# The row maximum of the first mixer's softmax: from a subtraction on GpSimd to a bias in ScalarE's exponential

## The chip, the cores and the metric

The program runs on one core of a Trainium2 chip. The time is device time in microseconds (us) from the start to the end of one execution. The engines have their own instruction streams and wait for each other through semaphores: PE (TensorE, matrix products), DVE (VectorE), ACT (ScalarE), POOL (GpSimd) and SP, which issues the transfers. PEld is PE's loading of weights.

## The reference

Four layers work on x of shape (4, 96, 32, 32). Each has a mixer and then a mixture of four expert networks, and both are added to x. Only the first mixer is touched here. It is attention in windows of 8 by 8 positions, 12 heads of 8 channels, with a bias for relative positions:

```python
qkv = xw @ w_qkv.T + b_qkv
qkv = qkv.reshape(-1, L, 3, h, d).transpose(2, 0, 3, 1, 4)
q, k, v = (qkv[0], qkv[1], qkv[2])
attn = jnp.einsum('nhld,nhmd->nhlm', q, k) * scale
bias = bias_table[rel_idx.reshape(-1)].reshape(L, L, h).transpose(2, 0, 1)
attn = jax.nn.softmax(attn + bias[None], axis=-1)
out = jnp.einsum('nhlm,nhmd->nlhd', attn, v).reshape(-1, L, Cc)
out = out @ w_proj.T + b_proj
```

L is 64 (one window), h is 12, d is 8. The softmax takes the largest score of each row and head away before the exponential. There are 64 windows in all.

## The kernel before

The first mixer works through 8 chunks of 512 positions, that is 8 windows each. A chunk c has four pairs p of windows, 32 pairs in all. A pair's scores fill 128 partitions (two windows of 64 queries) by 768 columns (12 heads of 64 keys). The bodies of chunks 0, 1, 6 and 7 are written out, chunks 2 to 5 are two passes of a loop, and every engine's program is an order written out by hand; what stands later in an engine's program waits for what stands ahead of it.

For one pair the steps are:
1. `l0_scores` on PE (L849, L850) makes the scores in PSUM. It needs the masked keys and the low parts of the queries.
2. `l0_softmax` on DVE (L970, L973) scales the scores, adds the bias into the tile `sbuf_s` (two buffers, by p modulo 2; in the profile its name is arena), and takes each head's maximum into `rsum`. The prediction calls the four of a chunk S0 to S3; S0 of a chunk runs at the end of the chunk before.
3. `l0_subtract` on POOL (L980) takes the maximum away.
4. `l0_exp_scalar` on ACT (L1120) makes the exponential of all 768 columns in one instruction.
5. `l0_turn` on PE (L859) transposes, `l0_take_turned` on ACT (L1126) copies the result to SBUF, `l0_values` on PE (L870) multiplies with the values, `l0_average` on DVE (L993, L1000) divides by the sum of the row.

Between the pairs of chunk c stand the products for chunk c + 1. `l0_k_tensor` on PE (L798 to L800) makes the keys in three groups of four heads, in two banks of PSUM: group 2 uses the bank of group 0 and so waits for DVE's low part of group 0. ACT copies each group as its high part (`l0_take_k`, L1108), DVE makes the low part (`l0_k_low`, L1018), POOL masks it by head (`l0_mask_keys`, L1204). The products for the values (`l0_v_tensor`, L823) use the bank of group 1 and wait for the low part of that group; DVE copies them (`l0_take_values`, L1012). The queries follow in the same way, also in three groups (L798 to L800; ACT L1115, DVE L1027). For chunk c + 2, DVE normalises the rows (`norm_stats`, `norm_rstd`, L415 to L430 and L389 to L400), PE transposes them (L471), ACT copies them (`l0_take_chunk`, L1099, L1101), POOL makes their low part (`l0_split_chunk`, L1210), and the keys of that chunk need it. Chunks 6 and 7 normalise nothing ahead.

The programs in one chunk, with what the steps of the prediction need:
- DVE: S1, normalisation, S2, average of pair 3 of the chunk before, three low parts of K, values, S3, average 0, two low parts of Q, the rest of the normalisation, third low part of Q, average 1, S0 of the next chunk, update of x, average 2.
- ACT: turned 0, exponential 1, a result, three K copies, turned 1, exponential 2, a result, two Q copies, turned 2, exponential 3, third Q copy, a result, an update, turned 3, exponential 0 of the next chunk, a result, the chunk after next.
- PE: turn 0, scores 2, values 3 of the chunk before, K, V, turn 1, scores 3, values 0, two groups of Q, turn 2, values 1, third group of Q, projection, scores 0 of the next chunk, turn 3, scores 1 of the next chunk, values 2, transposes of the chunk after next.

Of the kernel before, what the change touches and what calls it, by code (L numbers as in the profile page):

```python
# [19 lines left out]
ALU = mybir.AluOpType  # L20
ACT = mybir.ActivationFunctionType
AX = mybir.AxisListType
# [62 lines left out]
def metaformer_kernel(nc, d, out):  # L85
    ctx = ExitStack()
    with ctx:
# [3 lines left out]
        def sem(name):  # L91
            return ctx.enter_context(nc.semaphore(name))
# [153 lines left out]
        class s:  # L246
# [64 lines left out]
            l0_kst = sem("l0_kst")  # L311
            l0_s_ready = sem("l0_s_ready")
            l0_s_used = sem("l0_s_used")
            l0_sub = sem("l0_sub")
            l0_exp = sem("l0_exp")
            l0_pt_ready = sem("l0_pt_ready")
            l0_pt_evac = sem("l0_pt_evac")
# [644 lines left out]
        def l0_softmax(dve, c, p):  # L962

            i = 4 * c + p
            dve.wait_ge(s.l0_s_ready, i + 1)
            need(dve, s.l0_pt_ready, i - 1)
            z = sbuf_s[:, p % 2, :]
            z3 = z.rearrange("q (h m) -> q h m", m=WL)
            sc = PS[:, 2:4, :].rearrange("q a b -> q (a b)")[:, 0:NH * WL]
            dve.scalar_tensor_tensor(out=z, in0=sc, scalar=SCALE, in1=bias.rearrange("q h m -> q (h m)"),  # L970
                                     op0=ALU.mult, op1=ALU.add).then_inc(s.l0_s_used, 1)
            dve.wait_ge(s.l0_s_used, i + 1)
            dve.tensor_reduce(rsum[:, p % 2, :], z3, AX.X, ALU.max).then_inc(s.l0_soft, 1)  # L973

        def l0_subtract(pool, c, p):

            i = 4 * c + p
            pool.wait_ge(s.l0_soft, i + 1)
            z3 = sbuf_s[:, p % 2, :].rearrange("q (h m) -> q h m", m=WL)
            pool.tensor_tensor(z3, z3, rsum[:, p % 2, :].unsqueeze(2).to_broadcast((P, NH, WL)), ALU.subtract  # L980
                               ).then_inc(s.l0_sub, 1)

        def l0_average(dve, c, p):

# [45 lines left out]
        def l0_vector(dve):  # L1030
            def body(b, first, last):
                for j in range(2):
                    c, tail, more, ahead = 2 * b + j, not (first and j == 0), not (last and j), not last
                    st = Steps(dve, s.prep_steps, PREP_STEPS, c + 2)
                    l0_softmax(dve, c, 1)
                    if last and j:
                        ffn_first_low(dve, 0)
                    if ahead:
                        norm_stats(st, c + 2, c + 2)
                        norm_rstd(st, 1e-6)  # L1040
                    l0_softmax(dve, c, 2)
                    if tail:
                        l0_average(dve, c - 1, 3)
                    if more:
                        for g in range(NG):
                            l0_k_low(dve, c + 1, g)
                        l0_take_values(dve, c + 1, 1 - j)
                    else:
                        late = Steps(dve, s.late_steps, 0, 0)
                        late_taps(late)  # L1050
                    l0_softmax(dve, c, 3)
                    l0_average(dve, c, 0)
                    if more:
                        l0_q_low(dve, c + 1, 0)
                        l0_q_low(dve, c + 1, 1)
                    else:
                        late_splits(late)
                    if ahead:
                        for part in range(2):
                            norm_apply(st, c + 2, c + 2, j, part)  # L1060
                        st.close()
                    if more:
                        l0_q_low(dve, c + 1, 2)
                    l0_average(dve, c, 1)
                    if more:
                        l0_softmax(dve, c + 1, 0)
                    if tail:
                        add_update(dve, c - 1, c - 1, TR)
                    if last and not j:
                        ffn_first_norm(dve, 0)  # L1070
                    l0_average(dve, c, 2)
# [44 lines left out]

        def l0_exp_scalar(act, c, p):
            i = 4 * c + p
            act.wait_ge(s.l0_sub, i + 1)
            act.activation(sbuf_s[:, p % 2, :], sbuf_s[:, p % 2, :], ACT.Exp).then_inc(s.l0_exp, 1)  # L1120

        def l0_take_turned(act, c, p):
            i = 4 * c + p
# [88 lines left out]
        def l0_pool(pool):  # L1212
            def body(b, first, last):
                for j in range(2):
                    c, more, ahead = 2 * b + j, not (last and j), not last
                    l0_subtract(pool, c, 2)
                    if more:
                        for g in range(NG):
                            l0_mask_keys(pool, c + 1, 1 - j, g)
                    l0_subtract(pool, c, 3)  # L1220
                    if more:
                        l0_subtract(pool, c + 1, 0)
                        l0_subtract(pool, c + 1, 1)
                    if ahead:
                        l0_split_chunk(pool, c + 2, j)

# [2 lines left out]
                l0_mask_keys(pool, 0, 0, g)  # L1229
            l0_split_chunk(pool, 1, 1)  # L1230
            split_low(pool, 0)
            l0_subtract(pool, 0, 0)
            l0_subtract(pool, 0, 1)
            body(0, True, False)
            with pool.Fori(1, B - 1) as b:
                body(b, False, False)
# [949 lines left out]
```

## Time and profile before

| | |
|---|---|
| time, median of 3 runs | 1468.78 us (1466.56 to 1476.24) |
| the profiled execution | 1468.95 us, span 1467.2 us |
| mean granted TensorE clock | 0.834 of full speed |
| busy: PE, DVE, ACT, POOL | 1142.9, 1119.5, 802.5, 221.1 us |
| first mixer, from the first softmax | 76 us to about 310 us |

Times in the rows count from the start of the span. Busy time is the time in which an engine worked on an instruction; a PE that is busy is not a PE at its peak. In rows of the order of time, the bracket at the end says how long the engine had been idle before the instruction, and what ended that wait.

### The profile page before, as it was taken

The numbers are of one execution on the slowest core, as the hardware profiler recorded it, in microseconds if no ns is written. First come the engines' busy times: TensorE is split into PE (matmuls) and PEld (weight loads), VectorE is DVE, ScalarE is ACT, GpSimd is POOL, SyncE is SP. The second block draws the span as 40 slices with busy tenths as digits, with TensorE's granted clock in tenths as the row PEclk, the third lists the DMA queues.
The fourth block names the chain that finished last, engine by engine and source line by source line (L and its number), as shares of the span: only waits on it lengthen the run. The fifth ranks groups of instructions, "written<-read, shape, count | busy, mean of one in ns | idle before, by whom it ended". The sixth has DMA issues, their size and how long they took to land.

```text
span 1467.2 us, 18540 instructions
## 1 busy us (share of the span) xinstructions
PE 1142.9 (78%) x5466; PEld 850.4 (58%) x5466; DVE 1119.5 (76%) x3278; ACT 802.5 (55%) x1319; POOL 221.1 (15%) x146
## 2 busy tenths in 40 slices
PE   4678788788999656999988899997263545299998
PEld 2377778776777444677766667774132322167776
DVE  6576776758788675888854678877999999878775
ACT  0233343437888413788851478887143333268887
POOL 3343443410000100000010000004131406000000
PEclk9777786859999855999999999998565656589999
DMA  4210000000000100000010000000000000000000
GB/s 99 11 33 1 1 0 0 1 1 1 1 1 1 33 1 1 1 0 1 1 33 1 1 1 1 1 1 1 0 1 0 0 1 0 0 1 12 11 7 17
DMA packets 15194, 10.16 MB, mean 7 GB/s; under 512 B 12267, under 2 KB 13852, under 8 KB 15108
## 3 DMA queue, kind: packets, MB, share of 16 engines
q1 hardware_dynamic: 15108, 9.12, 3.1%
q8 instruction: 41, 0.67, 0.2%
q14 instruction: 45, 0.37, 0.1%
HBM read 7.15 MB, written 1.57 MB: 6 GB/s over the span
## 4 chain that ended last, share of the span: by engine, by line
PE 43%; DVE 32%; issue 16%; ACT 6%; POOL 2%; DVEq 0%; DMA 0%; ACTq 0%; POOLq 0%; SPq 0%
PE PS L490 5%; PE PS L492 4%; PE PS L491 4%; PE PS L1386 4%; PE PS L1389 4%; PE PS L1387 4%; DVE arena_r L1375 3%; PE PS L1349 3%; DVE stage L440 2%; ACT PS L1365 2%; PE PS L471 2%; PE PS L870 1%; DVE T L1403 1%; ACT oc L1335 1%; DVE stats L415 1%
## 5 line engine op out<-in xcount | busy, mean ns | idle before, releaser
L1375 DVE TENSOR_TENSOR arena_r<-PS,arena_r 128x512 fp32r<-128x512 f32 x384 | 259.4, 686 | 92.9 <-ACT arena_r L1370 89.6
L1365 ACT ACTIVATE PS<-PS,b 128x512 f32<-128x512 f32 x384 | 252.7, 658 | 106.1 <-PE PS L492 96.6
L1370 ACT ACTIVATE arena_r<-PS 128x512 fp32r<-128x512 f32 x384 | 229.3, 597 | 12.2
L1386 PE MATMUL PS<-arena_r,w2h 128*96 128x512 f32 x384 | 153.4, 399 | 0.0
L1389 PE MATMUL PS<-arena_r,w2h 128*96 128x512 f32 x384 | 151.9, 395 | 0.0
L1387 PE MATMUL PS<-arena_r,w2l 128*96 128x512 f32 x384 | 151.7, 395 | 0.0
L1403 DVE SCALAR_TENSOR_TENSOR T<-PS,gout,T 128x96 f32<-128x96 f32 x480 | 118.7, 310 | 36.2 <-PE PS L1349 34.9
L596 POOL TENSOR_TENSOR w1l<-arena,w1h 96x1536 fp32r<-96x1536 f32 x4 | 13.7, 3436 | 682.8 <-ACT w2h L590 682.8
L471 PE MATMUL PS<-ident,stage 128*96 128x128 f32 x256 | 50.0, 330 | 62.1 <-DVE stage L440 41.2
L490 PE MATMUL PS<-xh,w1h 96*128 96x512 f32 x192 | 86.1, 448 | 15.1 <-DVE arena_r L1375 15.1
L1335 ACT ACTIVATE oc<-PS,b 96x512 f32<-96x512 f32 x128 | 86.4, 675 | 8.1 <-PE PS L1389 8.1
L490 PE MATMUL PS<-arena_r,w1h 96*128 96x512 f32 x192 | 82.0, 427 | 8.1 <-DVE arena_r L1375 8.1
L479 PE MATMUL PS<-ident,oc 96*128 96x96 f32 x128 | 23.4, 325 | 78.0 <-DVE T L485 47.6
L440 DVE TENSOR_SCALAR stage<-T,meanvar,nwt 128x96 f32<-128x96 f32 (+1 forms) x256 | 78.1, 367 | 3.0 <-DVE stage L440 1.4
L1387 PEld LDWEIGHTS PS<-arena_r,w2l 128*96 128x96 f32 x384 | 63.2, 164 | 27.3
L1349 PEld LDWEIGHTS PS<-ident,oc 96*128 96x128 f32 x512 | 48.5, 140 | 52.2 <-ACT oc L1335 48.9
L492 PE MATMUL PS<-xl,w1h 96*128 96x512 f32 x192 | 78.5, 409 | 0.0
L491 PE MATMUL PS<-xh,w1l 96*128 96x512 f32 x192 | 78.5, 409 | 0.0
L1389 PEld LDWEIGHTS PS<-arena_r,w2h 128*96 128x96 f32 x384 | 62.3, 162 | 27.6
L492 PE MATMUL PS<-arena_r,w1h 96*128 96x512 f32 x192 | 75.8, 395 | 0.0
L1349 PE MATMUL PS<-ident,oc 96*128 96x96 f32 x512 | 69.2, 258 | 8.2 <-ACT oc L1335 5.3
L491 PE MATMUL PS<-arena_r,w1l 96*128 96x512 f32 x192 | 75.1, 391 | 0.0
(299 smaller groups left out, 2665.5 us busy)
## 6 DMA issues: line engine op xcount, KB each, us to landing
arena<-in_L_ffn_w_dram SPq DMA_DIRECT2D x8, 576.0 KB, 5.6
arena<-in_x_dram SPq DMA_DIRECT2D x4, 384.0 KB, 5.5
out_dram<-arena SPq DMA_DIRECT2D x8, 192.0 KB, 2.0
arena<-arena SPq DMA_DIRECT2D x24, 16.0 KB, 2.9
arena<-in_L_conv_conv_w_dram SPq DMA_DIRECT2D x1, 324.0 KB, 3.1
arena<-in_L_conv_w_qkv_dram SPq DMA_DIRECT2D x1, 108.0 KB
w1raw<-in_L_conv_w_qkv_dram SPq DMA_DIRECT2D x1, 108.0 KB, 2.4
arena<-in_L_ffn_b_dram SPq DMA_DIRECT2D x4, 6.0 KB
```

The lines of the kernel that those rows point to most:

```text
L440: ins = dve.tensor_scalar(stage[:, slot, t:t + 1, :], tile(c, t), meanvar[:, first + t, 0:1], nwt[:, 1, first + t:first + t + 1], ALU.subt ...
L490: pe.matmul(o, wh, ah, start=True, stop=False)
L491: pe.matmul(o, wl, ah, start=False, stop=False)
L492: return pe.matmul(o, wh, al, start=False, stop=True)
L1349: ins = pe.transpose(PS[:, YT, t * C:(t + 1) * C], oc[:, e % 2, t * P:(t + 1) * P], ident[0:C, 0:C])
L1365: act.activation(PS[:, k % 3, :], PS[:, k % 3, :], ACT.Gelu, bias=b1[:, l, k:k + 1]).then_inc(s.gelu_done, 1)
L1370: act.activation(hidh[:, k % (DEPTH + 1), :], PS[:, k % 3, :], ACT.Copy).then_inc(s.hi_done, 1)
L1375: engine.tensor_tensor(hidl[:, kk, :], PS[:, k % 3, :], hidh[:, kk, :].bitcast(F32), ALU.subtract).then_inc(s.lo_done, 1)
L1386: pe.matmul(o, w2h[:, k, :], hidh[:, kk, :], start=(j == 0), stop=False)
L1387: pe.matmul(o, w2l[:, k, :], hidh[:, kk, :], start=False, stop=False)
L1389: pe.matmul(o, w2h[:, k, :], hidl[:, kk, :], start=False, stop=(j == KPE - 1)).then_inc(s.w2_done, 1)
L1403: ins = dve.scalar_tensor_tensor(out=hstage[:, 0, t:t + 1, :] if leaves else tile(c, t), in0=PS[:, YT:YT + 1, t * C:(t + 1) * C], scalar=g ...
```

## The change

The scores are now stored with their sign turned: the first instruction of `l0_softmax` makes minus the scaled score minus the bias, and the second takes the minimum, which is minus the maximum. `l0_exp_scalar` makes, for each of the 12 heads, one exponential of 64 columns of minus the stored value plus the minimum as bias (a column of `rsum`, one number per partition), and waits for DVE itself. `l0_subtract` and its semaphore are gone, and POOL's program keeps the masks and the low parts of the chunks. In DVE's program the three low parts of K, which stood together behind S2 and an average, are placed one ahead of S2, one behind S2 and one behind the average.

```diff
-            dve.scalar_tensor_tensor(out=z, in0=sc, scalar=SCALE, in1=bias.rearrange("q h m -> q (h m)"),
-                                     op0=ALU.mult, op1=ALU.add).then_inc(s.l0_s_used, 1)
+            dve.scalar_tensor_tensor(out=z, in0=sc, scalar=-SCALE, in1=bias.rearrange("q h m -> q (h m)"),
+                                     op0=ALU.mult, op1=ALU.subtract).then_inc(s.l0_s_used, 1)
             dve.wait_ge(s.l0_s_used, i + 1)
-            dve.tensor_reduce(rsum[:, p % 2, :], z3, AX.X, ALU.max).then_inc(s.l0_soft, 1)
-
-        def l0_subtract(pool, c, p):
-
-            i = 4 * c + p
-            pool.wait_ge(s.l0_soft, i + 1)
-            z3 = sbuf_s[:, p % 2, :].rearrange("q (h m) -> q h m", m=WL)
-            pool.tensor_tensor(z3, z3, rsum[:, p % 2, :].unsqueeze(2).to_broadcast((P, NH, WL)), ALU.subtract
-                               ).then_inc(s.l0_sub, 1)
+            dve.tensor_reduce(rsum[:, p % 2, :], z3, AX.X, ALU.min).then_inc(s.l0_soft, 1)
...
+                    if more:
+                        l0_k_low(dve, c + 1, 0)
                     l0_softmax(dve, c, 2)
+                    if more:
+                        l0_k_low(dve, c + 1, 1)
                     if tail:
                         l0_average(dve, c - 1, 3)
                     if more:
-                        for g in range(NG):
-                            l0_k_low(dve, c + 1, g)
+                        l0_k_low(dve, c + 1, 2)
                         l0_take_values(dve, c + 1, 1 - j)
...
         def l0_exp_scalar(act, c, p):
             i = 4 * c + p
-            act.wait_ge(s.l0_sub, i + 1)
-            act.activation(sbuf_s[:, p % 2, :], sbuf_s[:, p % 2, :], ACT.Exp).then_inc(s.l0_exp, 1)
+            act.wait_ge(s.l0_soft, i + 1)
+            for h in range(NH):
+                z = sbuf_s[:, p % 2, h * WL:(h + 1) * WL]
+                ins = act.activation(z, z, ACT.Exp, scale=-1.0, bias=rsum[:, p % 2, h:h + 1])
+            ins.then_inc(s.l0_exp, 1)
...
                     c, more, ahead = 2 * b + j, not (last and j), not last
-                    l0_subtract(pool, c, 2)
                     if more:
                         for g in range(NG):
                             l0_mask_keys(pool, c + 1, 1 - j, g)
-                    l0_subtract(pool, c, 3)
-                    if more:
-                        l0_subtract(pool, c + 1, 0)
-                        l0_subtract(pool, c + 1, 1)
                     if ahead:
                         l0_split_chunk(pool, c + 2, j)
```

On DVE, in the body of chunk 1, from S2 to the copy of the values, before:

```order
L970 SCALAR_TENSOR_TENSOR arena<-PS,arena 128x768 [waits l0_pt_ready,l0_s_ready,prep_steps]
L973 TENSOR_REDUCE arena<-arena 128x12 [waits l0_s_used]
L993 RECIPROCAL arena<-PS 64x12 [waits l0_aot_ready,l0_pv_ready]
L993 RECIPROCAL arena<-PS 64x12
L1000 TENSOR_TENSOR arena<-PS,arena 64x96 [waits l0_aosteps]
L1000 TENSOR_TENSOR arena<-PS,arena 64x96
L1018 TENSOR_TENSOR arena_r<-PS,arena_r 64x256 [waits l0_qk_evac] x3
L1012 COPY arena<-PS 64x24x8 [waits l0_pv_ready,l0_v_ready]
```

The same place with the change, where L969 and L972 are S2 and L1009 is a low part of K (`l0_qk_evac` is ACT's copy of the group):

```order
L1009 TENSOR_TENSOR arena_r<-PS,arena_r 64x256 [waits l0_qk_evac,prep_steps]
L969 SCALAR_TENSOR_TENSOR arena<-PS,arena 128x768 [waits l0_pt_ready,l0_s_ready]
L972 TENSOR_REDUCE arena<-arena 128x12 [waits l0_s_used]
L1009 TENSOR_TENSOR arena_r<-PS,arena_r 64x256 [waits l0_qk_evac]
L984 RECIPROCAL arena<-PS 64x12 [waits l0_aot_ready,l0_pv_ready]
L984 RECIPROCAL arena<-PS 64x12
L991 TENSOR_TENSOR arena<-PS,arena 64x96 [waits l0_aosteps]
L991 TENSOR_TENSOR arena<-PS,arena 64x96
L1009 TENSOR_TENSOR arena_r<-PS,arena_r 64x256 [waits l0_qk_evac]
L1003 COPY arena<-PS 64x24x8 [waits l0_pv_ready,l0_v_ready]
```

S2 now stands behind a wait for ACT's copy of K group 0, and the low parts of groups 0 and 1 stand ahead of the average.

On ACT, in the body of chunk 0, from turned 0 to turned 1 (L1123), with the change; before, the two rows L1116 were one row, L1120, of 128x768 that waited for `l0_sub`:

```order
L1123 ACTIVATE arena<-PS 128x768 [waits l0_pv_ready,l0_pt_ready]
L1116 ACTIVATE arena<-arena 128x64 [waits l0_soft]
L1116 ACTIVATE arena<-arena 128x64 x11
L1135 ACTIVATE arena<-PS 96x2x8x8 [waits l0_aot_ready]
L1102 ACTIVATE arena_r<-PS 128x256 [waits l0_kst,l0_qk_ready]
L1102 ACTIVATE arena_r<-PS 128x256 [waits l0_qk_ready] x2
```

The order of ACT's steps is unchanged; the copies of K (L1102) still stand behind exponential 1.

## Rows read from the trace of the kernel before

**Rows 1.** Stretches S0 to S0, chunks 0 to 6: length; PE, PEld, DVE, ACT, POOL busy; PEclk.
```profile
76.04:100.76 24.72, 18.77 (x113) 18.08 (x114) 18.28 (x51) 8.58 (x14) 11.51 (x7) 0.71 0.19 39
100.76:134.51 33.75, 29.11 (x152) 27.26 (x151) 21.23 (x59) 12.08 (x23) 12.73 (x8) 0.65 0.00 1
134.51:164.31 29.80, 23.42 (x157) 21.74 (x156) 21.73 (x60) 11.87 (x23) 12.73 (x8) 0.80 0.00 1
164.31:192.71 28.40, 22.46 (x156) 20.78 (x155) 21.52 (x61) 11.86 (x23) 12.73 (x8) 0.82 0.01 1
192.71:220.36 27.65, 22.05 (x156) 20.51 (x155) 21.51 (x60) 12.09 (x23) 12.74 (x8) 0.88 0.00 0
220.36:254.30 33.94, 28.91 (x155) 27.14 (x154) 21.70 (x60) 11.97 (x23) 12.73 (x8) 0.67 0.00 0
254.30:277.17 22.87, 20.96 (x156) 19.73 (x155) 16.30 (x36) 12.09 (x23) 12.70 (x8) 0.90 0.00 1
```

**Rows 2.** Waits in the first mixer: us in total, times, longest.
```profile
ACT arena L1120 <- POOL arena L980: 30.1, 13, 12.0
PE PS L798 <- DVE arena_r L1018: 19.3, 7, 3.7
```

**Rows 3.** The subtraction's line: ns shortest, median, longest, first and last start.
```profile
L980 POOL TENSOR_TENSOR arena<-arena x32: 1470/1472/1474, 78.1 to 297.3; 128x768 f32<-128x768 f32 x32
```

**Rows 4.** ACT in order of time elsewhere: start, length (us), line, idle before.
```profile
349.90 0.67 ACT L1335 ACTIVATE oc<-PS,b 96x512 f32<-96x512 f32 x1
350.47 0.65 ACT L1365 ACTIVATE PS<-PS,b 128x512 f32<-128x512 f32 x1
...
354.62 0.59 ACT L1262 ACTIVATE arena_r<-PS 96x512 fp32r<-96x512 f32 x1
...
1008.61 2.01 ACT L1889 ACTIVATE arena<-arena 96x1024 f32<-96x1024 f32 x2 [0.18 <-DVE arena L1958]
```

**Rows 5.** ACT in order of time, chunk 4.
```profile
196.24 0.84 ACT L1120 ACTIVATE arena<-arena 128x768 f32<-128x768 f32 x1 [2.15 <-POOL arena L980]
...
199.78 0.81 ACT L1126 ACTIVATE arena<-PS 128x768 f32<-128x768 f32 x1 [0.16 <-PE PS L859]
...
203.29 0.38 ACT L1108 ACTIVATE arena_r<-PS 128x256 fp32r<-128x256 f32 x1 [0.53 <-PE PS L800]
...
211.57 0.81 ACT L1126 ACTIVATE arena<-PS 128x768 f32<-128x768 f32 x1 [2.46 <-PE PS L859]
...
215.76 0.81 ACT L1126 ACTIVATE arena<-PS 128x768 f32<-128x768 f32 x1
...
217.81 0.60 ACT L1115 ACTIVATE arena_r<-PS 128x512 fp32r<-128x512 f32 x1 [0.51 <-PE PS L800]
```

**Rows 6.** DVE and PE in order of time, chunk 4.
```profile
204.13 0.96 DVE L970 SCALAR_TENSOR_TENSOR arena<-PS,arena 128x768 f32<-128x768 f32 x1 [0.21 <-DVE nwt L400]
205.12 0.95 DVE L973 TENSOR_REDUCE arena<-arena 128x12 f32<-128x768 f32 x1
...
206.95 0.76 DVE L1018 TENSOR_TENSOR arena_r<-PS,arena_r 64x256 fp32r<-64x256 f32 x2
...
207.42 0.38 PE L798 MATMUL PS<-xh,arena_r 97*128 97x256 f32 x1 [3.55 <-DVE arena_r L1018]
...
208.49 1.86 PE L823 MATMUL PS<-arena 97*128 97x96 f32 x8
...
214.90 0.82 PE L859 MATMUL PS<-ident,arena 128*128 128x128 f32 x6
```

**Rows 7.** A line of the normalisation: ns shortest, median, longest.
```profile
L392 DVE TENSOR_SCALAR nwt<-nwt x9: 170/1191/1197, 24.1 to 281.8; 128x4 int32<-128x4 int32 x8, 128x8 int32<-128x8 int32 x1
```

**Rows 8.** ACT in chunks 0 and 6, and S2 of chunk 6, in order of time.
```profile
97.62 0.60 ACT L1115 ACTIVATE arena_r<-PS 128x512 fp32r<-128x512 f32 x1 [0.52 <-PE PS L800]
...
262.70 0.96 DVE L970 SCALAR_TENSOR_TENSOR arena<-PS,arena 128x768 f32<-128x768 f32 x1 [1.67 <-PE PS L850]
...
274.77 0.60 ACT L1115 ACTIVATE arena_r<-PS 128x512 fp32r<-128x512 f32 x1 [0.52 <-PE PS L800]
```

More of the change, by code:

```diff
@@ L313, in metaformer_kernel @@
             l0_s_used = sem("l0_s_used")
-            l0_sub = sem("l0_sub")
             l0_exp = sem("l0_exp")
@@ L1231, in l0_pool @@
             split_low(pool, 0)
-            l0_subtract(pool, 0, 0)
-            l0_subtract(pool, 0, 1)
             body(0, True, False)
```

## The prediction

> **What bounds the kernel now.** I read four views: the busy time by stretch, the waits of the first mixer, the order of time of one chunk on each engine, and the lengths of the lines that the change touches. The mixer has no engine that is always busy. From the first scores of one chunk to those of the next it takes 27.65 to 29.80 us in chunks 2 to 4, with DVE busy for 21.5 of them, PE 22, ACT 12, POOL 12.7 [rows 1]. So it is bound by a chain that runs through all engines, and what a step costs is what it adds to that chain. Chunks 1 and 5 took 33.75 and 33.94 us at a mean granted clock of 0.65 and 0.67 (the levels are 2.4 and 1.2 GHz), and chunk 6, which normalises nothing ahead, 22.87 [rows 1].
>
> POOL's subtraction takes 1.47 us in each of the 32 pairs [rows 3]. But the exponential waited for it in only 13 of 32, for 30.1 us, of which 12.0 is the first one of all, ahead of the mixer's bodies [rows 2]. In the others the stored scores had been ready, and the exponential waited for its turn in ACT's program, behind the turned scores of the pair before. The other long wait is PE's: the third group of K waits 19.3 us in 7 chunks for DVE's low part of K [rows 2], 3.55 us of it in chunk 4 [rows 6].
>
> **The price of twelve small exponentials.** No row shows a 64-column exponential with a bias. One of 768 columns takes 0.84 us [rows 5], two of 1024 in a row 2.01 [rows 4]. Successive instructions overlap: one with a bias that takes 0.67 us is followed by the next after 0.57, so by 0.10 [rows 4]. Hence one of 1024 takes (2.01 + 0.10) / 2 = 1.055, a column (1.055 - 0.84) / 256 = 0.00084, and 64 columns 0.25. A bias adds 0.67 - 0.59 = 0.08 at 512 columns [rows 4]. That makes 0.33 us for one and, less the overlap, one every 0.23: ACT is taken for 12 x 0.23 = 2.76 us (before 0.84 - 0.10 = 0.74), and the last ends 11 x 0.23 + 0.33 = 2.86 us after the first begins. The bounds: if a bias costs nothing in the pace, one every 0.15 (1.8 us); if such short ones do not overlap at all, one every 0.33 (4.0 us). I take 0.23, since it is put together from ACT's own rows with a bias and with SBUF on both sides.
>
> From minimum to last exponential this makes some 2.9 us, where 1.47 + 0.84 and two hand-overs made 2.4: the direct chain gains nothing. What remains is 2.0 us more of ACT in each pair, against an earlier K.
>
> **One chunk, step by step** (chunk 4, times as in the rows). (1) S0's reduction released POOL 1.5 us ahead of the exponential of 196.24 [rows 3, 5], so the new one starts at 194.7 and leaves ACT free at 197.46, where the old left it at 196.24 + 0.74 = 196.98: ACT's following steps come 0.5 later. (2) Turned 0 (199.78 before [rows 5]) comes at 200.3; exponential 1 then holds ACT from 201.0 to 203.75. Behind it stand a result (0.25) and the copy of K group 0, which waited for PE before and came at 203.29 [rows 5]: it now comes at 204.0 and ends at 204.4. DVE's low part of group 0 (0.4, half of 0.76 [rows 6]) must precede S2, which so starts at 204.85 instead of 204.13 [rows 6]: 0.7 later. (3) The gain: K group 2 runs beside S2, and V needs only the low part of group 1, ready behind S2 (0.96 + 0.95 [rows 6]) at 207.2. V starts at 207.25 instead of 208.49 [rows 6]: 1.2 earlier. (4) Turned 1 comes at 210.35 instead of 211.57 [rows 5], but exponential 2 then holds ACT until 213.8; PE's turn 2, at 214.90 before [rows 6], can go at 214.0, and the result and two copies of Q behind the exponential put turned 2 at 215.1 (before 215.76 [rows 5]). (5) Exponential 3 holds ACT from 215.8 to 218.55, and the third copy of Q stands behind it: 218.55 instead of 217.81 [rows 5]. DVE's low part of Q, the next scores and S0 hang on that copy. The chunk ends 0.75 later: the gain at V is eaten by two longer exponentials behind it.
>
> From S0 to that copy this makes 218.55 - 192.71 = 25.85 us, and from there to the next S0 2.55 as before (220.36 - 217.81 [rows 1, 5]): 28.4 for a chunk at a mixed clock. **Chunks 2 to 4**: 3 x 28.4 - (29.80 + 28.40 + 27.65) [rows 1] = -0.65 us. **Chunks 1 and 5**: at the low clock PE's own products from V on outlast the exponentials, so most of the 1.2 us at V stays: -2.4 for both. **Chunk 6**: no normalisation stands between S1 and S2, so nothing hides that S2 now waits for a copy behind exponential 1. S2 began at 262.70 [rows 8]; with ACT 0.5 late, exponential 1 at 262.6 to 265.35, result, copy and low part, it begins at 266.45. V comes 1.9 later, exponentials 2 and 3 add 2 us in all, and the third copy of Q moves from 274.77 [rows 8] to 278.85: +4.1. **Chunk 0**: the same with the first exponential 0.5 late; S2 waits 2 us, and the copy of 97.62 [rows 8] comes at 100.4: +2.8. **Chunk 7** has no K or Q behind its exponentials, and PE, at the low clock, reaches each turn no sooner: 0. Sum -0.65 - 2.4 + 4.1 + 2.8 = +3.9 us on the profiled 1468.95: **1473 us**. The median, 1468.78, differs by 0.2.
>
> At nothing I cost the turned sign and the minimum (same two instructions on the same shapes) and the earlier masks on POOL, which are needed only for the next scores; if POOL came too late there, S0 would show it. POOL's low part of the next chunk no longer queues behind a subtraction: DVE's L392 takes 0.17 us alone and 1.19 in most chunks [rows 7], in which POOL worked beside it. That could end the normalisation up to 1 us earlier, but S2 then waits for the copy of K just the same, so 0.
>
> The Trainium skill (SBUF — State Buffer, Who interferes with whom) says that such a DVE instruction and a GpSimd one exclude each other for the whole instruction; L392's two lengths agree. By that rule alone the change would give back up to 1 us in each of five chunks, 1468 instead of 1473; that is rival (d) below.
>
> The Trainium skill (ScalarE: Activation LUTs, Rules for kernel authors) budgets about 0.3 us for each activation with a bias pointer plus 0.83 ns an element, and speaks against twelve of them. An estimate from it is 12 x 0.35 = 4.2 us a pair, which is near the upper bound above and the second rival.
>
> **The rivals.** (a) *A cheap pace*, one every 0.15 us: two exponentials behind V give 1.9 us back, those ahead of S2 0.65, where the normalisation then ends last. -2.6 in chunks 2 to 4, -3.5 and -3.8 in 0 and 6, -1.6 in 1 and 5, together -18: 1455. For it: nothing depends from one head on the next. Against it: 0.57 us of pace at 512 columns holds the bias. (b) *No overlap*, one every 0.33: 1.2 us more in each of four exponentials, 4.8 us in chunks 0, 2 to 4 and 6 and 3.6 in 1 and 5, +31: 1504, slower. It decides from 0.27 us on, where the excess passes 1%. Against it: every pair in a row overlaps by 0.10 [rows 4]. (c) *The clock*. A chunk takes 28.4 us, or 33.85 - 1.2 = 32.6 where the clock stays low as in chunks 1 and 5 [rows 1]; each that changes sides is worth 4.2. PE's gaps move: the 3.55 us ahead of K group 2 [rows 6] shrinks, and gaps of some 2 us appear ahead of V and of the next scores. Three more low chunks give 1486, both old ones freed 1465. (d) *The normalisation, not ACT's copy, ends last ahead of S2*: without a subtraction in its way L392 falls from 1.19 to 0.17 [rows 7], and in chunks 1 to 5 the low part of K follows it up to 1 us earlier: -5, 1468. For it: the copy is only some 0.3 us behind the normalisation's old end (204.0 to 204.1). Against it: POOL still has the next chunk's low part to make just then, and a DVE that comes earlier meets the same copy.
>
> **How the numbers follow.** Forecast 0.55; (a) 0.06; (b) 0.07; (c) low 0.12, high 0.10; (d) 0.10. A measurement of this kernel can tell about 1% (14.7 us) from no change. Below 1454: most of (a) where it meets a better clock, 0.06. Above 1483.5: (b) and most of (c) low, 0.17. Within: 0.77. The range, 1459 to 1487, reaches from both low chunks freed at a pace of 0.21 to three more low ones, and leaves out (b) and the extreme of (a).
>
> **What would show it.** The 64-column lines on ACT: 0.33 us long, 0.23 apart. S0 to S0: 28.4 in a mixed chunk, 27 in chunk 6, 27.5 in chunk 0. K group 2 no longer waits 3.5 us; S2 waits for ACT's K copy in chunks 0 and 6. The forecast is wrong if the pace is outside 0.20 to 0.26, if the granted clock of the mixer shifts by more than two chunks, or if L392 stays at 1.19.

## The result, and the profile after

The changed kernel takes 1481.84 us (median of 11 runs, 1477.23 to 1485.69) against 1467.19 us of the kernel before (11 runs beside it): a ratio of 1.0092, interval 1.0072 to 1.0111. That is 14.65 us slower. The forecast was 1473 us, 3.9 us above the profiled 1468.95; the time lies in the range of 1459 to 1487, near its upper end.

The profiled execution took 1478.81 us with a span of 1477.1 (before 1467.2), 9.9 us more. All of it lies in the first mixer. From S0 of chunk 0 to S0 of chunk 7 it now takes 213.66 us instead of 201.13 [rows 1], 12.5 more; ahead of that it gained 1.1 us, behind it 1.5. The stretches from S0 to S0 after the change, to be held against [rows 1] (columns: stretch and length; PE, PEld, DVE, ACT, POOL busy with counts; PEclk; DMA share; GB/s):

```profile
74.90:106.79 31.89, 24.43 (x113) 23.38 (x114) 18.12 (x51) 16.86 (x58) 5.70 (x3) 0.55 0.15 31
106.79:135.12 28.33, 22.71 (x152) 21.02 (x151) 20.83 (x60) 19.54 (x67) 6.98 (x4) 0.85 0.00 1
135.12:165.78 30.66, 25.98 (x157) 24.43 (x156) 21.43 (x61) 20.03 (x67) 6.97 (x4) 0.72 0.00 1
165.78:196.55 30.77, 25.84 (x156) 24.30 (x155) 21.42 (x60) 20.03 (x67) 6.98 (x4) 0.72 0.01 2
196.55:227.30 30.75, 25.83 (x156) 24.28 (x155) 21.32 (x60) 20.04 (x67) 6.99 (x4) 0.72 0.00 0
227.30:258.02 30.72, 25.80 (x156) 24.25 (x155) 21.39 (x61) 19.99 (x67) 6.98 (x4) 0.72 0.00 0
258.02:288.56 30.54, 25.63 (x155) 24.12 (x154) 16.39 (x35) 20.02 (x67) 6.98 (x4) 0.72 0.00 1
```

Two things stand out. POOL is down from 12.7 to 7.0 us a chunk and ACT up from 12 to 20, as the diff says. And the irregular row of before, with two slow chunks at 0.65 and 0.67 and one fast one at 0.90 [rows 1], has become a pattern: five chunks in a row at a granted clock of 0.72 and 30.5 to 30.8 us each. Even chunk 6, which normalises nothing ahead, takes as long as the others.

The exponentials (line: ns shortest, median, longest; first and last start; form), and the line of the normalisation that [rows 7] showed:

```profile
L1116 ACT ACTIVATE arena<-arena x384: 331/336/350, 76.9 to 313.3; 128x64 f32<-128x64 f32 x192
L392 DVE TENSOR_SCALAR nwt<-nwt x8: 171/172/1220, 22.8 to 235.1; 128x4 int32<-128x4 int32 x8
```

One takes 0.336 us (forecast 0.33). The median of L392 is down from 1.19 us to 0.17, but what held it is not gone. In each of chunks 1 to 5 one instruction of the normalisation still takes 1.10 to 1.22 us: L429 in chunk 1, L391 in chunk 2, and L392 itself in chunks 3 to 5. Chunk 3 of the kernel before, then chunks 1 to 3 of the changed one (start, length, engine, line):

```profile
172.15 1.27 POOL L1210 TENSOR_TENSOR xl<-arena,xh 96x512 fp32r<-96x512 f32 x1
172.25 1.19 DVE L392 TENSOR_SCALAR nwt<-nwt 128x4 int32<-128x4 int32 x1
...
114.57 1.10 DVE L429 TENSOR_SCALAR nwt<-meanvar 128x4 f32<-128x4 f32 x1
142.79 1.19 DVE L391 TENSOR_SCALAR nwt<-nwt 128x4 int32<-128x4 int32 x1
173.50 1.28 POOL L1207 TENSOR_TENSOR xl<-arena,xh 96x512 fp32r<-96x512 f32 x1 [18.39 <-ACT xh L1095]
173.59 1.22 DVE L392 TENSOR_SCALAR nwt<-nwt 128x4 int32<-128x4 int32 x1
```

Beside it stands POOL's low part of the next chunk, before the change and after it, and not the subtraction; the DVE instruction ends as POOL's does (173.50 + 1.28 and 173.59 + 1.22).

One chunk in three stretches, chunk 3 (S0 to the transposes of the chunk after next, these to the end of S3's scores on PE, and from there to the next S0; same columns):

```profile
165.78:171.13 5.35, 3.21 (x29) 2.87 (x27) 4.30 (x8) 3.94 (x14) 0.00 (x0) 0.89 0.01 3
171.13:186.50 15.37, 14.58 (x67) 14.23 (x68) 10.51 (x35) 7.33 (x24) 6.98 (x4) 0.50 0.00 1
186.50:196.55 10.05, 8.04 (x62) 7.20 (x62) 6.61 (x17) 8.76 (x31) 0.00 (x0) 0.97 0.01 2
```

In the middle stretch PE runs at 0.50, the lower of its two levels (1.2 GHz), from beginning to end, and is busy for 14.58 of 15.37 us. The same stretch of chunks 2, 4, 5 and 6 takes 15.30 to 15.40 us, at 0.50 each time. Chunk 3 in order of time, on PE, ACT and DVE, and two rows of chunk 6 (start, length, engine, line; in brackets the idle time before and what ended it):

```profile
164.68 0.38 PE L848 MATMUL PS<-arena_r 128*128 128x256 f32 x1 [2.01 <-DVE arena_r L1018]
171.13 1.06 PE L470 MATMUL PS<-ident,stage 128*96 128x128 f32 x4 [1.99 <-ACT arena L1135]
174.29 2.96 ACT L1116 ACTIVATE arena<-arena 128x64 f32<-128x64 f32 x12
178.79 0.38 ACT L1102 ACTIVATE arena_r<-PS 128x256 fp32r<-128x256 f32 x1 [1.09 <-PE PS L799]
179.21 0.43 DVE L1009 TENSOR_TENSOR arena_r<-PS,arena_r 64x256 fp32r<-64x256 f32 x1 [2.44 <-ACT arena_r L1102]
179.66 0.96 DVE L969 SCALAR_TENSOR_TENSOR arena<-PS,arena 128x768 f32<-128x768 f32 x1
191.16 2.96 ACT L1116 ACTIVATE arena<-arena 128x64 f32<-128x64 f32 x12
194.02 0.58 ACT L1109 ACTIVATE arena_r<-PS 128x512 fp32r<-128x512 f32 x1
195.45 0.38 PE L848 MATMUL PS<-arena_r 128*128 128x256 f32 x1 [2.00 <-DVE arena_r L1018]
...
271.39 0.43 DVE L1009 TENSOR_TENSOR arena_r<-PS,arena_r 64x256 fp32r<-64x256 f32 x1 [7.06 <-ACT arena_r L1102]
271.85 0.96 DVE L969 SCALAR_TENSOR_TENSOR arena<-PS,arena 128x768 f32<-128x768 f32 x1
```

Twelve exponentials take 2.96 us, one every (2.96 - 0.336) / 11 = 0.24 us. Ahead of the first scores of these chunks PE now stands idle for 2.0 us, because the low part of the third Q copy is late (0.51 us ahead of those of chunks 3 to 5 before), and ahead of the chunk transposes for another 1.99 (0.60 to 1.39 before), because a result's copy stands behind exponential 0. Exponential 1 ends at 177.25; then ACT waits 1.09 us more for PE's product of K, which PE makes at the low clock. So S2 starts at 179.66, 13.9 us after S0, where the prediction had 12.1. In chunk 6 DVE waits 7.06 us for the copy of K.

### The profile page after: what moved, and what is told of

It reads as the page before. It is cut to its first block, busy times and chain, and to the rows that moved or that the text cites. A ratio compares the mean times of both kernels' runs of the same rounds, so it can differ in the third digit from the quotient of the medians.

```text
span 1477.1 us, 18846 instructions
## 1 busy us (share of the span) xinstructions
PE 1151.6 (78%) x5466; PEld 859.3 (58%) x5466; DVE 1114.2 (75%) x3278; ACT 867.2 (59%) x1671; POOL 174.6 (12%) x114
## 4 chain that ended last, share of the span: by engine, by line
PE 49%; DVE 30%; issue 10%; ACT 9%; DVEq 0%; DMA 0%; ACTq 0%; SPq 0%
PE PS L489 5%; PE PS L491 4%; PE PS L490 4%; PE PS L1376 4%; PE PS L1379 4%; PE PS L1377 4%; PE PS L1339 3%; DVE arena_r L1365 3%; ACT arena L1116 3%; PE PS L869 3%; DVE stage L439 2%; ACT PS L1355 2%; PE PS L470 2%; PE PS L858 2%; ACT oc L1325 1%
## 5 line engine op out<-in xcount | busy, mean ns | idle before, releaser
L1116 ACT ACTIVATE arena<-arena 128x64 f32<-128x64 f32 x384 | 94.9, 336 | 14.8 <-DVE arena L972 14.8
L489 PE MATMUL PS<-xh,w1h 96*128 96x512 f32 x192 | 86.2, 449 | 15.3 <-DVE arena_r L1365 15.3
L478 PE MATMUL PS<-ident,oc 96*128 96x96 f32 x128 | 22.9, 319 | 78.1 <-DVE T L484 47.7
L470 PEld LDWEIGHTS PS<-ident,stage 128*96 128x96 f32 x256 | 33.3, 154 | 75.6 <-DVE stage L439 45.4
```

The source lines that it names most:

```text
L470: ins = pe.transpose(PS[0:C, bank, t * P:(t + 1) * P], stage[:, slot, t, :], ident[:, :])
L489: pe.matmul(o, wh, ah, start=True, stop=False)
L1116: ins = act.activation(z, z, ACT.Exp, scale=-1.0, bias=rsum[:, p % 2, h:h + 1])
```

## The experiments

Four theories stood against each other. A: ACT is held 2 us longer a pair, and what stands behind the exponentials is late. B: the gap ahead of the chunk transposes lets the clock fall, and K and V are then made at the low clock. C and D split theory A by pairs: C says that exponentials 0 and 1 cost (ahead of the transposes and of K), D that 2 and 3 cost (ahead of the Q copies).

**One part alone: the places of K's low parts.** The kernel before, its subtraction and its one exponential kept; only the diff's part on `l0_k_low` done.

> Only the new places of the low parts of K; the maximum is still subtracted on POOL and one exponential of 768 columns follows. Chain theory (A: the longer hold of ACT by the twelve exponentials is what costs): the 1.2 us at V come through in chunks 1 to 5, S2 of chunk 6 waits 2 to 3 us for the copy of K, so 1461 to 1466. Clock theory (B: the changed gaps of PE put the K and V products of every chunk at the low clock): the gap of 1.4 us ahead of the transposed chunk stays as it was, so the clock pattern stays irregular as in the kernel before, with two low chunks, and the same 1461 to 1466; a regular pattern of low K stretches here would mean that the placement alone makes it, 1475 to 1485.

Measured 1463.10 us, ratio 0.9956 (0.9920 to 0.9991): 4.5 us faster. Chunks 0 and 6 of its trace:

```profile
75.79:105.94 30.15, 23.94 (x113) 22.89 (x114) 18.45 (x52) 8.58 (x14) 11.50 (x7) 0.56 0.15 32
245.18:272.28 27.10, 23.28 (x155) 21.62 (x154) 16.44 (x35) 11.86 (x23) 12.72 (x8) 0.81 0.00 1
```

These two take 5.4 and 4.2 us more than before (24.72 and 22.87 [rows 1]); chunks 1 to 5 together take 139.2 instead of 153.5 us. In chunk 6 S2 comes 11.6 us after S0 instead of 8.4, as it must wait for K's copy. In chunk 0 it comes only 0.9 later, and the rest goes with a clock of 0.56 (before 0.71). So in chunk 6 a good part of the loss belongs to the places, without any small exponential. For chunk 0 the traces do not settle it: with the old places it took 24.3 to 24.8 us in four of them but 30.09 at 0.56 in a fifth, the last run of this section, and with the new ones 25.26 at 0.84 in the run with small exponentials in pairs 2 and 3.

**The other part alone: twelve exponentials.** The changed kernel with the low parts of K at their old places.

> Only the twelve exponentials with a bias and no subtraction on POOL; the low parts of K stand together behind S2 and an average as before. Theory A: exponentials 2 and 3 delay the copies of Q by about 2 us in each of 7 chunks with nothing gained at V, so about 1480 to 1488, 2 us or more above the full change. Theory B: the gap ahead of the transposed chunk is 2 us as with the full change and the old gap of 3.5 us ahead of the third K group is back, so the clock is low in still more of each chunk: 1485 to 1500.

Measured 1478.54 us, ratio 1.0066 (1.0032 to 1.0100). Alone the exponentials cost some 10 us, and the new places, worth 4.5 alone, give nothing beside them (1481.84 with both; the intervals overlap). Both theories had expected more, 1480 at least and above the full change. Chunks 3 to 5 took 33.98, 34.10 and 34.04 us at clocks of 0.57, 0.65 and 0.65, while chunk 0, at 24.78, lost nothing, and chunk 6 took 25.62, 2.8 more than before.

**The gap ahead of the transposes filled (theory B).** Sixteen transposes of the identity into an unused bank:

```
+ pe.wait_ge(s.l0_pt_evac, 4 * c + 4)
+ for n in range(16):
+     pe.transpose(PS[:, 4, 0:P], ident[:, :], ident[:, :])
  pe.wait_ge(s.l0_aor, 4 * c + 2)      # ahead of the chunk transposes
```

> The full change, and 16 transposes of the identity into a free bank on PE in its gap ahead of the transposed chunk (some 1.8 us at the high clock; the results are overwritten). Theory B: with PE busy there the granted clock stays high through K, S2 begins 1.7 us earlier in each of six chunks, and the time falls by 8 to 14 us, to 1467 to 1474. Theory A: the chain through ACT is as long as before, so 1478 to 1484, or later by what the 16 overrun the gap.

Measured 1482.45 us, ratio 1.0093 (1.0057 to 1.0130): nothing gained. Chunks 2 to 4 of its trace:

```profile
132.09:160.18 28.09, 23.79 (x173) 21.92 (x172) 21.13 (x61) 19.34 (x67) 6.96 (x4) 0.88 0.01 2
160.18:196.35 36.17, 33.53 (x171) 31.79 (x170) 21.55 (x60) 20.25 (x67) 6.97 (x4) 0.60 0.00 1
196.35:224.84 28.49, 24.29 (x173) 22.75 (x172) 20.95 (x60) 19.41 (x67) 6.96 (x4) 0.85 0.00 1
```

The regular pattern is broken, so the gap takes part in it. But the low clock has only moved: chunks at 0.85 to 0.88 take 28.1 to 28.5 us, two others 36 at 0.60, and the sum over chunks 0 to 6 is 217.7 us (213.66 without the filling). Theory B as a cause by itself falls: 8 to 14 us were expected back. The two fast chunks are worth a note: at 0.88 and 0.85 a chunk of the changed kernel takes the 28.4 us that the prediction's walk gave it.

**One minimum for the whole row, one exponential.** The row's largest score over all 12 heads is taken away from each head; the POOL subtraction stays gone, the new places stay.

```
- dve.tensor_reduce(rsum[:, p % 2, :], z3, AX.X, ALU.min)
+ dve.tensor_reduce(rsum[:, p % 2, 0:1], z, AX.X, ALU.min)
- for h in range(NH): ...
+ act.activation(z, z, ACT.Exp, scale=-1.0, bias=rsum[:, p % 2, 0:1])
```

> One maximum for all 12 heads of a row instead of one per head (the softmax of each head does not depend on which number is taken away), so one exponential of 768 columns with a bias of one number per partition; POOL subtracts nothing and the low parts of K stand at their new places. ACT is held 0.8 us a pair instead of 2.9. Theory A: all that the twelve cost is gone and the subtraction's 1.5 us ahead of exponential 0 too: the 1.2 us at V and about 1 us ahead of the transposed chunk come through, 1450 to 1460. Theory B: PE's gap ahead of the transposed chunk shrinks below 1 us, the clock stays high for K, 1445 to 1458; if the clock still falls in each chunk, 1460 to 1470.

Measured 1460.31 us, ratio 0.9958 (0.9923 to 0.9992). The exponential takes 0.93 us instead of 0.84 (so the bias costs 0.09 at 768 columns), and the time is 21.5 us below the changed kernel's. The subtraction's removal is not what costs; the twelve instructions are.

**Which exponentials: pairs 0 and 1, or pairs 2 and 3.** Twelve small ones for two pairs of four, one large one with the row's minimum for the others (`if p in (0, 1)` on DVE's reduction and on ACT's exponential, and the reverse).

> Pairs 0 and 1 of each chunk as in the full change (a minimum per head, twelve exponentials), pairs 2 and 3 with one minimum per row and one exponential. Between one number per row everywhere (1460) and the full change (1482) lie 22 us. Theory C (the cost is exponential 0: the result behind it comes late, PE waits ahead of the transposed chunk, its clock falls and K runs at the low clock): most of the 22 are here, 1473 to 1480. Theory D (the cost is exponentials 2 and 3, which hold ACT ahead of the copies of Q that the next scores wait for): 1462 to 1467.

> The other half: twelve exponentials in pairs 2 and 3, one in pairs 0 and 1. Theory C: 1462 to 1467. Theory D: two holds of 2.0 us more ahead of the third copy of Q in each of 7 chunks, less what turn 2 and the copy waited for PE before (about 1 us): 1473 to 1483. If both halves cost about 11 us, the chain through ACT is as long as the sum of its holds, and if neither does, the cost comes from both together (the clock).

Small ones for 0 and 1 alone: 1460.95 us, 0.9958 (0.9936 to 0.9981), no more than with none. Small ones for 2 and 3 alone: 1471.80 us, 1.0023 (0.9990 to 1.0056), 11.5 more. Chunk 3 of the first as a stretch, and the rows of PE at its first scores and at the transposes in it:

```profile
154.61:181.84 27.23, 22.32 (x156) 20.67 (x155) 21.39 (x61) 16.08 (x45) 6.97 (x4) 0.87 0.01 2
```

```profile
153.51 0.38 PE L848 MATMUL PS<-arena_r 128*128 128x256 f32 x1 [0.51 <-DVE arena_r L1021]
160.12 1.06 PE L470 MATMUL PS<-ident,stage 128*96 128x128 f32 x4 [2.13 <-ACT arena L1142]
```

The gap of 2.1 us ahead of the transposes is there in full, and yet the chunk runs at 0.87 and takes 27.2 us. In the second the gaps stand the other way round (chunk 2, the rows of its first scores and of its transposes, then its stretch):

```profile
130.38 0.36 PE L848 MATMUL PS<-arena_r 128*128 128x256 f32 x1 [2.04 <-issue]
136.41 0.64 PE L470 MATMUL PS<-ident,stage 128*96 128x128 f32 x4 [0.36 <-ACT arena L1142]
```

```profile
131.37:163.75 32.38, 28.96 (x156) 26.93 (x155) 20.54 (x60) 16.53 (x45) 6.98 (x4) 0.66 0.00 1
```

Both times lie 1 us below what theory D gave (1462 to 1467, 1473 to 1483). So D stands for pairs 2 and 3, and C falls. But 0 + 11.5 is not the 21.5 us that all four cost: the first two cost 10 us only where the others are late too. In the changed kernel, with both gaps of 2 us, every chunk from 2 on reads 0.72. With the gap ahead of the transposes alone chunks 1 to 6 read 0.82 to 0.87, with the other alone 0.66 to 0.88. Both gaps do not always give 0.72: chunk 3 of the run with the exponentials only has them too, and reads 0.57.

**How much of the hold is free.** The same twelve instructions with no bias, so the maximum is not taken away.

> The full change with the twelve exponentials of 64 columns, but without a bias: the exponential of the plain score, the minimum is made and not used (left out: taking the maximum away). One every 0.15 to 0.16 us, 0.25 long, so ACT is held 1.9 us a pair instead of 2.9. If the time goes with ACT's hold (0.8 us at 1460, 2.9 us at 1482, 10 us of time for each us of hold), 1468 to 1473; if only the clock counts and PE's gap falls below a step, 1460 to 1464.

Measured 1457.88 us, ratio 0.9935 (0.9906 to 0.9963). One takes 0.242 us and twelve take 1.86, one every 0.147. First the line as a group (busy us and mean ns of one | idle before), then twelve of them in order of time:

```profile
L1116 ACT ACTIVATE arena<-arena 128x64 f32<-128x64 f32 x360 | 55.7, 244 | 13.8 <-DVE arena L972 13.7
```

```profile
196.96 1.86 ACT L1116 ACTIVATE arena<-arena 128x64 f32<-128x64 f32 x12
```

The number of instructions is that of the changed kernel; only the bias is gone, and 24 us with it. A hold of 1.9 us a pair costs nothing against one of 0.9; the next 1.1 us cost all of it. The time is below both forecasts, far below that of a cost in proportion to the hold (1468 to 1473) and 2 us below that of the clock (1460 to 1464). In chunk 3 of its trace the third Q copy follows exponential 3 directly, and PE's gap ahead of the next scores is 0.89 us, between the 0.51 of before and the 2.0 of the changed kernel.

**Twice as many.** 24 exponentials of 32 columns, each with its bias.

```
- for h in range(NH):            # 64 columns
+ for h in range(2 * NH):        # 32 columns, bias of head h // 2
```

> The whole change with 24 exponentials of 32 columns a pair in place of 12 of 64, each with its bias, so that ACT is held for 4.9 to 5.8 us a pair instead of 2.9 (0.20 to 0.24 from one to the next). A hold of 0.93 us gave 1460, of 1.86 us 1458, of 2.9 us 1482. Theory D with the whole hold on the path beyond about 1.9 us, at exponentials 2 and 3 of seven chunks: 2 to 2.9 us more at each, 28 to 40 us in all, 1510 to 1522. If the 24 us between 1.9 and 2.9 us were only a matter of the clock falling into a pattern, a longer hold adds little to the pattern: 1485 to 1500. Price of each exponential if the pace is by the instruction and not by the column: 0.22 or more at 32 columns; if by the column: 0.15.

Measured 1543.11 us, ratio 1.0531 (1.0476 to 1.0586). Chunk 2 as a stretch, and one pair's exponentials:

```profile
150.37:188.73 38.36, 29.79 (x156) 27.15 (x155) 21.49 (x61) 28.34 (x115) 6.97 (x4) 0.63 0.01 1
```

```profile
173.55 5.18 ACT L1116 ACTIVATE arena<-arena 128x32 f32<-128x32 f32 x24
```

One every (5.18 - 0.307) / 23 = 0.21 us: half the columns, nearly the same pace, so the price is by the instruction. A chunk takes 38.4 us instead of 30.7. The 2.2 us added to each of four exponentials come to 7.7 us a chunk, 3.5 times 2.2: beyond 2.96 us nearly all of the added hold lies on the chain, in all four pairs and not in two. It is not the clock's doing: the two chunks of this run that read 0.72 like the changed kernel's take 38.30 and 38.52 us. Both expectations were too low here (1522 at most).

**The third Q copy ahead of exponential 3.** The whole change, and two steps of ACT's program exchanged:

```
  l0_take_turned(act, c, 2)
+ if more:
+     l0_take_q(act, c + 1, 2)
  l0_exp_scalar(act, c, 3)
- if more:
-     l0_take_q(act, c + 1, 2)
```

> The whole change, and ACT copies the third pair of heads of Q ahead of the twelve exponentials of pair 3 instead of behind them. In the changed kernel the third Q matmul ends near 192.4 in chunk 3, its copy starts at 194.02 and the low part at 194.63, for which PE waits 2.00 us ahead of the next chunk's first scores. Theory D (what costs is the Q copies that stand behind exponentials 2 and 3): the copy starts 1.4 us earlier, turn 3 then waits for the later exponentials for some 0.3, so 1.1 to 1.5 us come back in each of chunks 0 to 6, 8 to 10 us in all, 1472 us, 1.003 of before; if the wait of 2.00 us was also what kept the clock low, more, down to 1465. Theory B (the gap ahead of the chunk transposes and the low clock behind it set the chunk's 30.7 us, whatever the Q copy does): 1478 to 1482 as the changed kernel. If the Q copy were hidden: also 1480.

Measured 1467.39 us, ratio 1.0015 (0.9982 to 1.0048). This one exchange gives back 14.4 us of medians and 0.0077 in the ratio, which is 11 us, and its interval lies wholly below that of the changed kernel (its runs scatter from 1459.92 to 1480.68). Chunk 5 of it in the same three stretches, and two rows of ACT and PE that answer to those above:

```profile
215.27:221.21 5.94, 3.54 (x29) 3.15 (x30) 3.83 (x8) 5.47 (x20) 0.00 (x0) 1.00 0.00 0
221.21:234.29 13.08, 10.99 (x68) 10.34 (x68) 10.44 (x36) 6.78 (x24) 6.96 (x4) 0.74 0.00 0
234.29:242.58 8.29, 7.65 (x60) 6.59 (x58) 6.60 (x18) 7.06 (x26) 0.00 (x0) 1.00 0.00 0
```

```profile
240.03 0.60 ACT L1109 ACTIVATE arena_r<-PS 128x512 fp32r<-128x512 f32 x1 [1.23 <-PE PS L799]
241.48 0.38 PE L848 MATMUL PS<-arena_r 128*128 128x256 f32 x1 [0.51 <-DVE arena_r L1018]
```

Now ACT waits for PE ahead of the copy, not PE for ACT behind it, and the gap ahead of the first scores is 0.51 us again; that ahead of the transposes is 1.40 instead of 1.99. The chunk takes 27.31 us instead of the 30.77 of the chunk above; chunks 2 to 6 all take 27.2 to 27.6. Stretch by stretch that is +0.59 (turn 3 now waits 1.09 us for the later exponential), -2.29 (turns, scores, K and V, about half of them now at the upper level) and -1.76 (the copy itself). Chunks 2 to 6 read 0.87 to 0.88 instead of 0.72. So theory D holds, at the third Q copy, and the larger part of what comes back lies in the stretch whose clock rose.

**The same, with the new places in chunks 1 to 5 only.**

```
- if more:
+ early = tail and ahead           # not in chunks 0 and 6
+ if early:
      l0_k_low(dve, c + 1, 0)      # and so on; otherwise at the old place
```

> The same as the run before (twelve exponentials with each head's own bias, third Q copy ahead of exponentials 3), and the low parts of K at their new places only in chunks 1 to 5, at the old ones in chunks 0 and 6. With one exponential a pair that restriction took 1460.3 to 1453.0, 7.3 us. Theory (the new places cost chunks 0 and 6 because S2 waits there for ACT's copy of K, whatever the exponentials do): 5 to 9 us below the run before, near 1465, 0.998 of before. If the places only moved the clock's low stretches about: within 3 us of the run before, of either sign.

Measured 1461.81 us (median), ratio 0.9999 (0.9961 to 1.0037). The interval overlaps that of the run before, so the times do not tell 5 us from 2. In the traces chunk 0 takes 24.26 us instead of 27.19 and chunk 6 26.56 instead of 27.17. The wait of S2 in those two chunks is gone, but in chunk 6 little of it reaches the end.

**The same restriction with one exponential a pair**, and that with the third Q copy ahead.

> One minimum per row and one exponential, with the new places of the low parts of K only in chunks 1 to 5; in chunks 0 and 6 they stand together behind S2 and the average as in the kernel before. With the placement alone chunk 0 took 30.2 us instead of 24.7 and chunk 6 27.1 instead of 22.9; with one number per row they took 29.4 and 24.0. Both theories: chunk 0 falls to 25 to 26 and chunk 6 to 22 to 23, so 1452 to 1457 where the clock of the others stays as it is.

> One exponential a pair with one minimum of the row over the twelve heads, low parts of K at the new places in chunks 1 to 5 only (1453.0 us), and the third Q copy ahead of exponential 3. Theory D: with a hold of 0.93 us the third Q copy stands at most 0.4 us late, so 0 to 0.4 us in each of seven chunks, 1450 to 1453, 0.99 of before. If the earlier copy pushes exponential 3 and turn 3 back instead: 1453 to 1457.

Measured 1452.99 us, ratio 0.9912 (0.9883 to 0.9940), and 1453.74 us, ratio 0.9916 (0.9880 to 0.9952). Chunks 0 and 6 of the first:

```profile
74.57:98.88 24.31, 17.72 (x113) 17.04 (x114) 17.95 (x51) 8.95 (x14) 5.65 (x3) 0.75 0.19 41
242.51:263.81 21.30, 19.46 (x156) 18.06 (x155) 16.27 (x36) 12.30 (x23) 6.95 (x4) 0.97 0.01 1
```

They took 29.35 and 23.95 us in the run with the new places everywhere. The exchange of the Q copy, worth 14 us at a hold of 2.96 us, shows no gain at 0.93 (1453.74 against 1452.99; theory D had 0 to 0.4 us a chunk, the other expectation 0 to 4 us lost). In the second run chunk 6 takes the same 21.30 us, but chunk 0, with its low parts at the old places, 30.09 at 0.56: what chunk 0 takes is not shown to follow the places. Both beat the kernel before and the changed kernel. They take one maximum per row instead of one per row and head; the softmax is the same as long as no head's scores lie so far below the row's largest that their exponentials vanish.

## Why the prediction was right and wrong

*The price of twelve exponentials* was right: 0.336 us long and 0.24 apart (forecast 0.33 and 0.23), put together from rows of other shapes with and without a bias. The run without a bias shows the two parts apart: 0.242 us and 0.147 without, 0.09 more of each with it. The Trainium skill (ScalarE: Activation LUTs, What ACT_TABLE_LOAD costs) states 186 ns + 0.833 ns a column, 93 ns more for a pointer as bias, and an overlap of some 93 ns; by it 64 columns take 0.239 and 0.332 us, and the rows agree. The budget of the Trainium skill (ScalarE: Activation LUTs, Rules for kernel authors), 0.3 us an activation and 0.83 ns an element without the overlap, 4.2 us a pair by the prediction's estimate, would have put the hold 1.2 us too high.

*The direct chain gains nothing* was right: the run with the row's minimum has the subtraction gone as well, and lies where the run with the places alone lies (0.9958 and 0.9956).

*L392 drops, and it is worth nothing* was wrong in its first half. Only L392's median dropped; the hold of 1.1 to 1.2 us stands in all five chunks as before, in three of them still on L392, which the prediction had named as a sign of being wrong. It comes from POOL's low part of the next chunk, which rival (d) had against itself, and not from a subtraction in the way. The second half stands: DVE waited for the copy of K behind the normalisation, 0.70 us in chunk 1 and 2.42 to 2.62 in chunks 2 to 5, so a shorter normalisation had nothing to give in these four. Rival (d) is out. The Trainium skill (SBUF — State Buffer, Who interferes with whom) has such a DVE instruction and a GpSimd one exclude each other for the whole instruction; the rows agree, as DVE's ends with POOL's. The 5 us that the prediction took from it did not come, because the change leaves the two beside each other.

*S2 waits for K's copy in chunks 0 and 6* was right, and too small. S2 of chunk 6 starts 13.83 us after S0 (8.40 before), and the run with the places alone shows that wait without any small exponential.

*The walk through one chunk* is where the sum failed, in steps (2), (3) and (5). Its places were right, its sizes only for a chunk at a high clock: the changed kernel's chunk 1 (28.33 us at 0.85) and two chunks of the run with the gap filled (28.09 and 28.49) stand at the forecast 28.4, and in that chunk 1 S2 comes 12.24 us after S0 (forecast 12.1). In the other chunks of the changed kernel, step (2) had K copied as soon as exponential 1 let ACT go, with S2 12.1 us after S0. In fact ACT was free and waited 1.09 us for PE, which made K at the lower level, and S2 came after 13.9. Step (3) had V 14.5 us after S0, 1.2 earlier than before (15.8); in chunk 3 it came after 16.3. Step (5) had the third Q copy 0.75 us late, starting 25.85 us after S0 began; it came at 194.02 - 165.78 = 28.24, and 2.53 us later the next S0, as forecast (2.55). Of these 2.4 us, 1.7 are step (2)'s.

Term by term, in us of change from the kernel before:

| stretch | forecast | measured |
|---|---|---|
| chunk 0 | +2.8 | +7.2 |
| chunks 1 and 5 | -2.4 | -8.6 |
| chunks 2 to 4 | -0.65 | +6.3 |
| chunk 6 | +4.1 | +7.7 |
| sum, S0(0) to S0(7) | +3.9 | +12.5 |

The two chunks that had been slow gained more than forecast, as their clock rose from 0.65 and 0.67 to 0.85 and 0.72; the others lost more, as theirs fell, chunk 6 from 0.90 to 0.72. That is rival (c), which the prediction kept apart as a matter of chance, 0.12 for more low chunks. It was not a matter of a chunk here and there: two gaps of 1.7 to 2.0 us stand in every chunk from 2 on. One is where the prediction had it, ahead of the next scores; the other is ahead of the chunk transposes, which it did not name, while the gap that it named ahead of V is 0.79 us. The step that failed was to put a mixed clock into the sum and leave the gaps' effect on it to a rival: the term of 28.4 us a chunk measured 30.66 to 30.77 in chunks 2 to 4. The condition in which it would be wrong, a clock shifted in more than two chunks, is what happened.

That the time lies in the range is partly luck. Chunks 1 and 5 gained 6.2 us more than forecast and the others lost 15 more, and the upper end came from another case, three more chunks as slow as chunks 1 and 5 had been.

How the 14.65 us divide between chain and clock is settled only for the third Q copy: with it ahead of exponential 3 the time is that of before within 0.5%, and the chunk's gain of 3.46 us is 1.76 of copy, 2.29 of products at a higher clock and 0.59 back. Why exponentials 0 and 1 cost nothing alone and 10 us beside the others is argued from the clock (0.82 to 0.87 alone, 0.72 with both gaps) and not shown by a run that holds the clock fixed. Each kernel has one trace, and the clock's pattern in other executions of it is not known.

## What to carry to other kernels

Cutting one operation into many on an engine that is idle for more than half of the time is not free: ask what stands behind it in that engine's program. Here a hold of 1.9 us was hidden and one of 3.0 cost 24 us, and exchanging two neighbouring steps gave back 11 (by the ratios) to 14 (by the medians). Where a change opens a gap on PE in every pass of a loop, work out the pass at both levels of the clock, and take as a rival that the lower one holds in every pass, instead of taking the mean of the passes before. And a line whose median falls does not show that a wait is gone: look at the lines beside it, to which it may have moved.

## What was not expected of the hardware

In these traces the granted clock came to repeat with the loop. Before, chunks took 22.9 to 33.9 us at 0.65 to 0.90; after, five in a row took 30.5 to 30.8 us at 0.72, with the lower level through the same 15.3 to 15.4 us of each chunk. Filling one of the two gaps with 16 transposes did not shorten the sum: it left chunks of 28 us at 0.88 beside chunks of 36 us at 0.60. And a bias read from memory cost 0.09 us of each instruction's length, with 64 columns as with 768, and at 64 as much of its pace, which over twelve instructions a pair decided between 1457.88 and 1481.84 us.
